# Expert results weighted as they leave PSUM and accumulated in DRAM by the scatter; zero rows and the first weight splits issued earlier

## The diff under test

The gate weight of each expert is computed for every token in the attention stage (`weigh`, with one more exponential on ScalarE) and travels with the dispatched row, beside the token's number. The expert result is multiplied by it as it is copied from PSUM, and the indirect scatter adds it (`compute_op=ALU.add`) to the token's row of `attended`. Two row tiles can hold the same token, so each scatter waits until the one before it has landed. The buffer `results`, the reading back (`combine`, `final_pair`) and the separate `mixture` are gone; the output is copied from `attended[1]` by eight transfers from DRAM to DRAM. The zero rows are stored as soon as the counts are there instead of after the table; the table has three steps fewer. The splits of experts 0 and 1 of layer 0 are done within steps 0, 1, 3 and 4 of `attention(0)`.

```diff
-SPARE = (E + IDLE) * P
-ROW = D + E
+TOKEN, WEIGHTS = D, D + 1
+ROW = WEIGHTS + E
...
-        results = [dram(f"results{l}", (SPARE + TOPK[l] * N, D)) for l in range(LAYERS)]
-        attended = [dram(f"attended{l}", (NT, P, D)) for l in range(LAYERS)]
+        attended = [dram(f"attended{l}", (N + P, D)) for l in range(LAYERS)]
...
-        ysb = sb("ysb", [P, 2, 4, D])
-        x2in = sb("x2in", [P, 2, D])
-        bests = sb("bests", [P, NT, 4])
-        mix = sb("mix", [P, NT, 4])
-        mix_sum = sb("mix_sum", [P, NT])
-        shares = sb("shares", [P, NT, 4])
+        y = sb("y", [P, 8, D])
+        y_share = sb("y_share", [P, 8])
...
-            def load_results(t):
-
-                K = TOPK[0]
-                gate(sp, added, adds(0, t.at - 1) if t.c > 1 else 0)
-                sp.dma_start(x2in[:, t.par, :], tile_of(attended[0][bass.ds(t.at, 1)])
-                             ).then_inc(results_loaded[t.par], 16)
-                src = results[0][SPARE:].rearrange("(t p k) d -> t p k d", k=K, p=P)
-                sp.dma_start(ysb[:, t.par, 0:K, :], src[bass.ds(t.at, 1)].rearrange(
-                    "a p k d -> (a p) k d")).then_inc(results_loaded[t.par], 16)
-
...
-                sp.wait_ge(table_ready, l + 1)
-                if l + 1 < LAYERS:
-                    sp.dma_start(wkv, a["wkv"][l + 1]).then_inc(wkv_loaded, 16)
+                sp.wait_ge(counts_ready, l + 1)
                 for e in range(0, E, 2):
                     c = sp.value_load(cnt_i[0:1, e:e + 1], min_val=0, max_val=N)
                     sp.dma_start(dispatched[l][bass.ds(c + e * REGION, P), :],
                                  zero_rows[:, :]).then_inc(zeros_stored, 16)
+                sp.wait_ge(table_ready, l + 1)
+                if l + 1 < LAYERS:
+                    sp.dma_start(wkv, a["wkv"][l + 1]).then_inc(wkv_loaded, 16)
                 for r in range(4):
                     sp.wait_ge(scattered[r], scatter_count(l, r, NT // 4))
                 for r in range(8):
                     sp.wait_ge(y_scattered[r], uses(l, r, 8) * 16 + HEAD_START)
-                sp.wait_ge(zeros_stored, 16 * (LAYERS * IDLE - 12 + E * (l + 1)))
+                sp.wait_ge(zeros_stored, 16 * (LAYERS * IDLE - 10 + E * (l + 1)))
 
                 def load(t):
                     at = sp.value_load(tab[0:1, ROWAT, bass.ds(t.at, 1)], min_val=0,
...
-                sp.dma_start(idle_part(k), idle_rows).then_inc(zeros_stored, 16)
+                sp.dma_start(idle_part(k), zero_rows[:, :]).then_inc(zeros_stored, 16)
+            for l in range(LAYERS):
+                sp.dma_start(attended[l][N:N + P], zero_rows[:, 0:D]).then_inc(zeros_stored, 16)
+
+            def load_x(l, t):
+                gate(sp, xg_done, t.at + (NT * l - 3))
+                src = (x_tiles, attended_tiles[0])[l]
+                sp.dma_start(xt[:, t.slot, :], tile_of(src[bass.ds(t.at, 1)])
+                             ).then_inc(x_loaded[t.slot], 16)
 
             with sp.Fori(0, NT // 4 - 1) as j:
                 for u in range(4):
-                    t = Tile(j, 4 + u)
-                    gate(sp, xg_done, t.at - 3)
-                    sp.dma_start(xt[:, t.slot, :], tile_of(x_tiles[bass.ds(t.at, 1)])
-                                 ).then_inc(x_loaded[t.slot], 16)
+                    load_x(0, Tile(j, 4 + u))
             experts(0)
             values(1)
             results_there(0)
             for t in range(4):
-                load_results(Tile(None, t))
+                load_x(1, Tile(None, t))
             with sp.Fori(0, NT // 4 - 1) as j:
                 for u in range(4):
-                    load_results(Tile(j, 4 + u))
+                    load_x(1, Tile(j, 4 + u))
             experts(1)
             results_there(1)
-
-            sp.wait_ge(raw_loaded, 16 * (LAYERS * E + 1))
-
-            def load_final(t):
-
-                if not isinstance(t.at, int):
-                    gate(sp, added, adds(1, t.at - 2 - t.par))
-                sp.dma_start(finals[:, t.slot, :, :], results[1][SPARE:].rearrange(
-                    "(t p k) d -> t p k d", k=4, p=P)[bass.ds(t.at, 1)].rearrange(
-                    "a p k d -> (a p) k d")).then_inc(finals_loaded[t.slot], 16)
-                sp.dma_start(x2[:, t.slot, :], tile_of(attended[1][bass.ds(t.at, 1)])
-                             ).then_inc(finals_loaded[t.slot], 16)
-
-            for t in range(4):
-                load_final(Tile(None, t))
-            with sp.Fori(0, NT // 4 - 1) as j:
-                for u in range(4):
-                    load_final(Tile(j, 4 + u))
+            sp.sem_inc(sums_there, 1)
+            for part in range(4):
+                rows_of = slice(part * N // 8, (part + 1) * N // 8)
+                sp.dma_start(a["out"][rows_of], attended[1][rows_of]).then_inc(out_stored, 16)
+            sp.wait_ge(out_stored, 16 * 8)
...
-            def split(slot, e, l, first_free=None, second_free=None):
-
-                gate(pool, bias_loaded, e * 16)
-                for done, count in first_free or ():
-                    gate(pool, done, count)
-                pool.dma_start(w_bias[:, slot, :], a["biases"][bass.ds(e, 1), :].partition_broadcast(P)
-                               .rearrange("p a n -> p (a n)")).then_inc(bias_loaded, 16)
-                gate(pool, raw_loaded, (e + 1) * 16)
-                for part in range(PARTS):
+            def split(slot, e, l, first_free=None, second_free=None, parts=range(PARTS)):
+
+                if 0 in parts:
+                    gate(pool, bias_loaded, e * 16)
+                    for done, count in first_free or ():
+                        gate(pool, done, count)
+                    pool.dma_start(w_bias[:, slot, :], a["biases"][bass.ds(e, 1), :].partition_broadcast(
+                        P).rearrange("p a n -> p (a n)")).then_inc(bias_loaded, 16)
+                    gate(pool, raw_loaded, (e + 1) * 16)
+                for part in parts:
                     if part == 2:
                         for done, count in second_free or ():
...
-                        if l == 0:
-                            need(pool, x_loaded[Q.slot], (Q.quad + 1) * 16)
-                        else:
-                            need(pool, added, adds(0, Q.at + 1))
+                        need(pool, x_loaded[Q.slot], x_count(l, Q))
 
                         need(pool, x2_done, T - 3)
                         need(pool, xn_done, T + 1)
                         pool.tensor_tensor(xg[:, Q.slot, :], xt[:, Q.slot, :], bo[:, l, :],
                                            ALU.add).then_inc(xg_done, 1)
+                    if l == 0 and s in (0, 1, 3, 4):
+                        expert, parts = s // 3, (0, 1) if s % 3 == 0 else (2, 3)
+                        split(expert, expert, 0, parts=parts)
+                        if parts[1] == PARTS - 1:
+                            pool.wait_ge(split_done, (expert + 1) * PARTS)
+                            load_raw(expert + 1, 0)
                 attention_steps(pool, step)
...
                         gate(pool, y_done, G + 1)
+                        if last := row_tile(l, j, s, 3):
+                            gate(pool, y_scattered[last.slot8], y_count(l, last) + 16)
                         pool.indirect_dma_start(
-                            out=results[l], out_offset=bass.IndirectOffsetOnAxis(
+                            out=attended[l], out_offset=bass.IndirectOffsetOnAxis(
                                 ap=y_at[:, t.slot8:t.slot8 + 1], axis=0),
-                            in_=y[:, t.slot8, :], in_offset=None
+                            in_=y[:, t.slot8, :], in_offset=None, compute_op=ALU.add
                         ).then_inc(y_scattered[t.slot8], 16)
+                for r in range(4):
+                    pool.wait_ge(x2_stored[r], 16 * (l + 1) * (NT // 4) + HEAD_START)
                 expert_steps(pool, l, step)
 
             attention(0)
-            split(0, 0, 0)
-            pool.wait_ge(split_done, PARTS)
-            load_raw(1, 0)
-            split(1, 1, 0)
-            pool.wait_ge(split_done, 2 * PARTS)
-            load_raw(2, 0)
             pool.wait_ge(table_ready, 1)
             experts(0)
             split(1, E + 1, 1)
                                    ACT.Copy).then_inc(pT_copied, 1)
...
+                        act.activation(rows[:, R.slot, TOKEN:TOKEN + 1],
+                                       token_ids[:, bass.ds(R.at, 1)], ACT.Copy)
                         act.activation(rows[:, R.slot, 0:D], x2[:, R.slot, 0:D], ACT.Identity,
                                        bias=rs2[:, 3:4], scale=rs2[:, 1:2]).then_inc(rows_done, 1)
                     if F:
                         need(act, pv_ready, TF)
                         for n in range(2):
                             copy_probs(n, TF)
+                    if C:
+                        need(act, below_done, C.at + NT * l + 1)
```

(188 more changed lines are left out.)

4 lines of the change are left out of this document (removed).

## What the kernel has to compute

```
x = x + tanh(g_xattn[0]) * xattn0(layernorm(x), ctx, ctx)      # 16 heads, 77 keys
x = x + tanh(g_ffn[0])   * ffn0(layernorm(x))                  # top 2 of 8
x = x + tanh(g_xattn[1]) * xattn1(layernorm(x), ctx, ctx)
x = x + tanh(g_ffn[1])   * ffn1(layernorm(x))                  # top 4 of 8

# ffn: weights = softmax over the logits of the chosen experts
for e in range(num_experts):
    h = relu(x @ W1[e] + b1[e])          # layer 1: clipped gate and up, gated
    y = h @ W2[e] + b2[e]
    out = out + y * weights[:, :, e] * mask[:, :, e]
```

## Where the time went without the edit

| what | value |
|---|---|
| median of 3 runs | 1226.56 us (1225.99 to 1231.98) |
| profiled execution, its own time | 1236.62 us |
| span of its trace | 1235.0 us |
| busy share of the span, PE / DVE / POOL / ACT | 80% / 58% / 42% / 42% |
| experts(0), 265 to 545 us | PE busy 261.8 of 280 us |
| attention(1), 590 to 770 us | PE busy 161.9 of 180 us, DVE 131.2 |
| split of weights, `w_lo` on POOL | 64 times, 2162 ns mean, 138.4 us in all |
| timeline, last scatter to `results` issued | 1184.0 us |
| chain of waits, table(1) | 780.80 us first step to 791.3 us last |

### Profiler output for the unedited kernel

One profiled execution on the slowest core, in us unless ns is written; L12 is line 12 of the kernel. 1 busy time (PEld: TensorE's weight loads), 2 busy tenths in 40 slices (PEclk: granted clock), 3 DMA queues, 4 the chain that ended last, 5 costly groups with the idle time before them and its releaser, 6 DMA issues.

```text
span 1235.0 us, 30030 instructions
## 1 busy us (share of the span) xinstructions
PE 986.8 (80%) x6286; PEld 878.2 (71%) x6287; DVE 717.6 (58%) x2125; ACT 521.8 (42%) x1131; POOL 523.5 (42%) x723
## 2 busy tenths in 40 slices
PE   1699998149989999972889998199999999889920
PEld 1688887138878888962778887178888888678820
DVE  3467776713333343336578786457767776566746
ACT  1244454024544444430345453055655565455510
POOL 4124444744637355625136566442524432542200
PEclk8699898569998999986799798599999999899975
DMA  7001111161333333225123222331312331331147
GB/s 228 9 18 54 52 44 48 69 232 54 126 133 111 114 122 119 70 84 130 40 60 102 95 79 80 110 116 59 120 58 66 125 100 62 112 112 62 49 170 252
DMA packets 63929, 118.81 MB, mean 96 GB/s; under 512 B 18967, under 2 KB 47767, under 8 KB 61604
## 3 DMA queue, kind: packets, MB, share of 16 engines
q0 software_dynamic: 15216, 71.50, 16.2%
q1 hardware_dynamic: 40500, 38.48, 10.9%
q10 hardware_dynamic: 8064, 7.38, 1.8%
HBM read 79.25 MB, written 38.08 MB: 95 GB/s over the span
## 4 chain that ended last, share of the span: by engine, by line
PE 40%; issue 21%; DVE 10%; POOLq 9%; POOL 8%; DMA 6%; ACT 3%; SPq 1%; DVEq 1%; ACTq 0%
PE ps L1336 9%; PE ps L1338 8%; PE ps L1344 8%; POOLq L640 8%; PE ps L1411 6%; POOL w_hi L516 4%; PE ps L1324 3%; POOL w_lo L519 2%; DMA x<-attended 2%; PE ps L1502 2%; PE ps L1368 1%; DMA results<-ysb,y_at 1%; POOL results L657 1%; PE ps L1380 1%; PE ps L1435 1%
## 5 line engine op out<-in xcount | busy, mean ns | idle before, releaser
L657 POOL DMA_INDIRECT results<-ysb,y_at x110 | 107.0, 973 | 320.9 <-issue 209.5
L770 ACT ACTIVATE ps<-w_bias 128x512 f32 (+1 forms) x330 | 172.7, 530 | 162.1 <-DVE ysb L1228 99.2
L1336 PE MATMUL ps<-w_hi,hT_hi 128*128 x596 | 149.7, 286 | 8.9 <-ACT hT_hi L806 8.9
L1338 PE MATMUL ps<-w_lo,hT_hi 128*128 x596 | 149.6, 285 | 0.0
L519 POOL TENSOR_TENSOR w_lo<-raw,w_hi 128x1024 fp32r<-128x1024 f32 (+1 forms) x64 | 138.4, 2162 | 11.8 <-POOL w_hi L516 11.8
L1336 PEld LDWEIGHTS ps<-w_hi,hT_hi 128*128 128x128 f32 x596 | 114.8, 193 | 15.7 <-issue 10.6
L806 ACT ACTIVATE hT_hi<-ps 128x512 fp32r<-128x512 f32 x149 | 84.8, 596 | 95.9 <-PE ps L1502 95.9
L1228 DVE COPY ysb<-ps 128x256 f32<-128x256 f32 x110 | 46.7, 424 | 132.9 <-PE ps L1344 131.3
L1338 PEld LDWEIGHTS ps<-w_lo,hT_hi 128*128 128x128 f32 x596 | 115.3, 193 | 4.2
L609 POOL DMA_INDIRECT dispatched<-rows,slot_at x96 | 95.7, 997 | 49.3 <-DVE rows L1046 21.9
L1242 DVE TENSOR_TENSOR hT_lo<-ps,hT_hi 128x512 fp32r<-128x512 f32 x149 | 99.0, 686 | 25.6 <-ACT hT_hi L806 25.6
(11 more groups left out here) (191 smaller groups left out, 2413.6 us busy)
## 6 DMA issues: line engine op xcount, KB each, us to landing
raw<-in_weights POOLq DMA_DIRECT2D x10, 2048.0 KB, 8.5
xm<-dispatched SPq DMA_DIRECT2D x110, 132.0 KB, 2.1
raw<-in_weights POOLq DMA_DIRECT2D x7, 1536.0 KB, 6.9
w_bias<-in_biases POOLq DMA_DIRECT2D x16, 640.0 KB, 4.2
raw<-results SPq DMA_DIRECT2D x16, 512.0 KB, 5.0
attended<-x ACTq DMA_DIRECT2D x32, 128.0 KB, 1.7
ysb<-results SPq DMA_DIRECT2D x16, 256.0 KB, 2.8
xt<-in_x SPq DMA_DIRECT2D x16, 128.0 KB, 2.1
```

What stands on the lines that cost most here:

```text
L657: pool.indirect_dma_start(out=results[l], out_offset=bass.IndirectOffsetOnAxis(ap=y_at[:, t.slot8:t.slot8 + 1], axis=0), in_=y[:, t.slot8, ...
L770: act.activation(cols, w_bias[:, bass.ds(slot, 1), at[0]:at[1]].rearrange("p a n -> p (a n)"), ACT.Copy).then_inc(done, 1)
L1336: pe.matmul(out, l_hi, r_hi, start=start and k == 0, stop=False, skip_group_check=not start)
L1338: pe.matmul(out, l_hi, r_lo, start=False, stop=False, skip_group_check=not start)
```

## A guess before measuring

The prediction took PE to bound the long stretches, with gains where PE stands still. Its terms summed as 1226.6 - 34 - 14 - 7 - 4 + 10, about 1178 us, range 1152 to 1222.

## Measured

Change in run time: +4.2%.

The changed kernel takes 1278.86 us (median of 4 runs, 1276.71 to 1287.97), the kernel before 1228.65 us. The ratio is 1.0421, 95% interval 1.0362 to 1.048: it is slower by 50 us, where some 50 us less were forecast.

The account below looks back on a forecast made before the run.

Parts of the forecast that it names:

- The step that failed: Result scatters: landing in 3 to 4 us fits a 5.4 us row tile of experts(1); late splits add 10 us.
- A premise that was too strong: Long stretches: PE bounds them, being busy 357 of 380 us in experts(1).
- The prediction's sentence on the slower side: Expert stages: adding scatter landing in 6.5 us makes tiles over 7 us, plus 140, some 1310 us; slower had chance 0.09.
- The tail: After the last scatter: 51 us become about 17, with a last scatter and a 2 MB copy; minus 34 us.
- The start of experts(0): Faster table and zero rows behind it give minus 22 us, splits in attention(0) cost 8; net minus 14.
- Attention(1) and the start of experts(1): Attention(1) without reading back on VectorE, minus 4 us; experts(1) start with zero rows off the path, three steps fewer, minus 7.

## Review

### Why the prediction was wrong

**The main cause.** The change made every scatter of expert results wait until the one before had landed, and this order costs some 113 us: with the adding scatters sent to eight separate DRAM tensors, so that none waits for its predecessor, and all else as changed (the eight partial sums are not added up), the kernel took 1165.49 us instead of 1278.86. The two expert stretches then were 320.3 and 382.3 us long, as before the change (320.3 and 382.8), against 363.0 and 452.7 with the order. The landings of the result scatters make 30% of the chain that ended last, against 1% before. The prediction had given these waits 10 us.

**The step that failed** is the comparison of the landing with the length of a row tile, which priced the waits at 10 us. The prediction set a landing of 3 to 4 us against a tile of 5.4 us in experts(1), said "that fits", and added a little for the splits. But the same engine program holds the splits, and it was nearly full before the change. Worked out from the trace of before: 71 scatters at 3.84 us (the median interval, of which the instruction is only 0.96 us, most of the rest reads and arithmetic on the table's entries) are 273 us, and six splits with their loads at 13.4 us are 80, together 353 of the 383 us of the stage. With the order it is 65 scatters at 4.6 us, six behind a weight load at 7.4 us, and the same 80 us: 424 us. The sum grew by 71 us and the stage by 70, to 453. So the 30 us that seem to be left over before absorbed nothing: POOL stood there too, before it could begin a split, mostly until PE had let go of the old weights, 10 us at the start of the stage and 2.5 to 5.5 us at each of the five later splits (its own table reads included). The profile before showed this budget: POOL, busy 42%, sat before the result scatters for 209.5 us in "issue", which waits for nothing and is no free time.

**A premise that was too strong** stands before that step: PE, busy 357 of 380 us, bounds the long stretches. In the trace of the kernel before, the chain that ended last runs between 270 and 540 us, in experts(0), for 44% through "issue", for 19% through reads and arithmetic in GpSimd's queue and for 18% through its splits, and for 9% through the three largest groups of matmuls. GpSimd paced layer 0 already; in layer 1 the chain went through both engines. A high busy share of PE did not show that PE was what the rest waited for.

**The prediction's sentence on the slower side** asked for a landing of 6.5 us. At 3.8 us, within the 3 to 4 that the forecast itself expected, the order was already too much. What mattered was POOL's step of 4.6 us against 3.84, and not the landing against the tile.

**What the order consists of.** Two parts were measured; in the runs with plain scatters the results are not summed.
- With a plain scatter instead of the adding one, order kept, the kernel took 1211.25 us: 68 us come from the addition's longer landing, 3.8 instead of 2.4 us. A wait for 2.4 us hides behind the 3.8 us that POOL needs anyway; one for 3.8 us and 0.8 us more does not. Without the order, plain and adding scatters made no difference (1170.5 and 1165.49 us), so it is the landing that someone waits for that costs, and not the traffic.
- The plain ordered scatters are still about 41 us slower than the plain unordered ones. These two runs differ most in the scatter behind a weight load, which lands up to 7.8 us after its issue: in 13 places the next one starts 8.0 us later on average with the order and 4.3 us without, 48 us in all. The late landing was there before the change too (up to 7.7 us), but nobody waited for it. With the weight loads cut to 128 columns the changed kernel took 1234.08 us, 45 us less. The prediction had named this wait and its size, and lost it in the 10 us.

Within these numbers, and not beside them, is a loss by PE's clock: the granted clock in experts(1) was 0.98 of the 2.4 GHz level before and 0.91 with the pauses, and the same matmuls took 367.9 instead of 358.8 us. The kernel without the order had 0.97 and 357.2 us.

In layer 0 the same backlog shows at the end of the stage: PE finished the keys of layer 1 at about 579 us and stood still for 26 us, where it was 15 us before the change. POOL still sent scatters, one every 5 us, until 589 us, and then split weights, before it took part in attention(1).

**Why the order is there.** The Trainium skill, page "DMA: Bandwidth & Descriptors", section "Rules for kernel authors", says that an accumulating transfer reads its destination and writes it later, that another write in between is lost, and that one has to wait for the earlier transfer's semaphore. No run here shows a lost addition: each kept the order or used separate tensors. The same page, section "Anatomy of one DMA — SWDGE (gpsimd) path", gives about 2.0 us plus bytes at 436 GB/s for a transfer issued by GpSimd, by which an estimate for 128 KB is 2.3 us. The plain scatter agrees, with 2.4 us in the trace; the adding one took 3.8 us, more than this estimate.

**What was right.** The tail was forecast at minus 34 us and gave minus 37.5 (51.0 to 13.5 us): the copy of 2 MB from DRAM to DRAM took about 10 us. The start of experts(0) was forecast at minus 14 net and gave minus 19.2; with the two splits put back behind attention(0) the kernel took 1290.66 us, 12 us more (give or take some us of noise). VectorE's last table step was 2.42 us long beside the splits and 0.31 us without them. Attention(1) and the start of experts(1) were forecast at minus 11 and gave minus 13.7. Together these are minus 70 us against minus 59 forecast, and the run without the order shows nearly all of them, 63 to 67 us below the kernel before. They were not given back by contention: they stand in the trace of the changed kernel, beside a loss of 112.6 us.

### What to carry to other kernels

Before an operation is made to wait, add up the whole program of the engine that will wait, with its sequencer work ("issue" in front of an instruction, register and table reads) and its other duties, and compare that with the stage; a latency shorter than one step of the engine that is taken for the bottleneck proves little. Ask the chain of waits, and not the busy share, which engine that is. Where accumulating transfers have to be ordered, independent scatters turn into a chain, and the landing time, the late ones behind a big load on the same queue included, becomes a duration. Several destinations in turn took the chain away here; adding them up has a price that was not measured.

### What the runs showed of the hardware

- The indirect scatter of 128 rows of 1 KB landed in 2.4 us plain and in 3.8 us adding (medians of 110), and its instruction on POOL was 0.96 us long plain and 1.56 us adding. The longer instruction did not lengthen POOL's step of 3.8 us, most of which is table reads of 0.29 us and register operations of 0.15 us in its queue.
- A scatter issued about 1 us behind a weight load of 1.5 or 2 MB on the same queue let its successor start 6.6 to 9.0 us later in 12 of 13 places when that waited for the landing; behind a load of 128 columns it was 4.6 to 5.0 us in 11 of 13.
- A step of VectorE on one partition with 273 elements took 2.42 us while POOL split weights, 0.31 us without.
